# A state-space stage entered in two halves: normalisation around the last expert, two gate blocks behind the step products, step times input on GpSimd

## The chip, the cores and the metric

The kernel runs on one core of one Trainium2 chip. A core has TensorE (PE in the profile, with its weight loads as PEld), VectorE (DVE), ScalarE (ACT), GpSimd (POOL) and SyncE (SP), which issues the DMAs. The metric is the device time of one execution in microseconds; a version's time is the median of several runs.

## What is computed

The reference is a two-layer post-norm decoder on 1024 tokens (8 blocks of 128) of width 256, in float32. Each of six sublayers is `x = layernorm(x + sublayer(x))`: two attentions and a mixture of 16 experts in the first layer; a selective state-space sublayer, an attention over a context and a feed-forward block in the second. The change touches the seam between the expert sublayer and the state-space sublayer, and the latter itself, which is this:

```
xp, z = split(x @ W_in)                      # 256 -> 512 and 512
xc  = silu(conv3(xp) + conv_b)               # along the tokens, channel by channel
dt_in, B, C = split(xc @ W_x)                # 128, 16 and 16 columns
dt  = softplus(dt_in @ W_dt + b_dt)          # the step
h_t = exp(dt_t * A) * h_(t-1) + dt_t * B_t * xc_t     # 16 states for each of 512 channels
y   = (sum over states of h_t * C_t + xc * D) * silu(z)
out = y @ W_out
```

## The kernel before

Every engine has its own instruction stream, written by hand; streams meet only in semaphores (`wait_ge` and `then_inc`). `at(name, n)` is the value that a semaphore has after its n-th event in the stage, and `EVENTS` gives the number of events of each stage. Stage C is the expert sublayer, stage D the state-space sublayer, stage K what follows. PSUM has 8 banks of 128x512, written `PS[:, i, :]` or `bank(i, ...)`.

**Stage C** takes the tokens in two chunks of 512. For an expert and a chunk (one k of 32) TensorE does `hidden` (24 matmuls into banks 0 to 3, L702), VectorE, ScalarE and GpSimd form the activation and its two parts (L1970 to L1982, L1241, L1578), TensorE does `outputs` (24 matmuls, L716, into banks 4 and 5 for the first chunk, 6 and 7 for the second), and VectorE's `accumulate` adds the result, times the gate, to `X` (L1990). The outputs of k are written behind the hidden layer of k + 1. Chunk 0 of the tokens is therefore complete after k = 30, chunk 1 after k = 31. Then come the statistics (`bn_stats` L2018, `bn_aggr` L2021), 1/sqrt(var + eps) as Ln and Exp on ScalarE (`inv_std8`, L1252 and L1254), the normalisation (L2025), 16 transposes on TensorE (L762, two for each token block, into banks 0 to 3) and four copies to `xT` on ScalarE (L1261).

**Stage D** is a loop over two chunks c of 512 tokens. The 512 channels are 4 blocks m of 128. In order on TensorE: 8 matmuls for xp (L772, banks 0 to 3), 8 for z, the gate (L778, banks 4 to 7), 4 for `dt_in` (L784, bank 0), 4 for B and C (L787, bank 3), 4 for the step (L793) and 4 small ones that turn C (L796, bank 7). ScalarE scales xp into `u_c` (L1268), VectorE adds the two neighbours of the convolution (L2038, L2041), ScalarE applies SiLU to it (L1272) and to the four blocks of z, into `sz` (L1275), copies `dt_in` (L1278) and B and C (`bc_rows`, L1280), and works through softplus as Abs, Exp, Ln for each m (L1286, L1288, L1290). VectorE ends softplus (L2049, `dt`), multiplies step by input (L2052, `dtu`), and writes 1e37 into the first token of each block of `dt` (L2055), so that the state starts anew there. SyncE writes B to memory and reads it back to all partitions (`b_rep`, four loads of 1 MB, L436 and L379).

**The state loop** of a chunk has 64 steps i = 4 s + m (16 states s). ScalarE makes the decay exp(A dt) in bank 4 + i % 2 (`decay`, L1298), GpSimd the drive dtu * B (L1599, four buffers, so drive n waits for scan n - 4), VectorE the scan over the tokens (L2066), TensorE turns the state (L808, 4 transposes) and sums over states (L816), with a scaled copy by ScalarE between (L1306). The turn of state s waits for all four scans of s. At the end of a chunk ScalarE and VectorE copy the sums out (L1319, L2070), TensorE turns them back (L829), VectorE adds xc * D (L2073) and multiplies by `sz` (L2077), TensorE applies W_out (L834) and VectorE does residual and statistics.

## Time and profile before

| | |
|---|---|
| time, median of 3 runs | 1431.34 us (1427.98 to 1432.62) |
| time of the profiled execution | 1432.36 us |
| its span | 1430.2 us |
| mean granted clock of TensorE | 0.953 of full speed |
| busy share: PE, DVE, ACT, POOL | 92%, 64%, 53%, 43% |
| last outputs of stage C (L716) begin | 667.11 us |
| first matmul of stage D (L772) begins, chunk 0 and chunk 1 | 681.26 and 823.97 us |
| first transpose of the state loop (L808), chunk 0 and chunk 1 | 723.74 and 864.03 us |

Times in a row are microseconds from the start of the span. A busy share is an average over stages with different limits, so the reading below goes stage by stage.

### The profile page before, as it was taken

The page shows a single profiled execution, that of the slowest core. Times are in us where ns is not written, and L with a number is a line of the kernel's source. Part 1 is how long each engine was busy: PE and PEld are TensorE (multiplying, and loading weights), DVE is VectorE, ACT ScalarE, POOL GpSimd, SP SyncE. Part 2 cuts the span into 40 slices and gives each one's busy share as a digit, 9 for nine tenths or more (in the row PEclk, how much of TensorE's full clock was granted, in tenths as well). Part 3 has the DMA queues.
Part 4 walks back from the last instruction along what each step waited for, and adds up shares of the span by engine and source line. Part 5 has one row for each costly group of instructions (what it writes and reads, how often), then busy time and mean ns, then how long its engine had stood idle before and what let it go on. Part 6 is the DMA issues. An engine that isn't in the chain of part 4 may idle for free. (4 is left out here: it accounts for less than half of the span.)

```text
span 1430.2 us, 23226 instructions
## 1 busy us (share of the span) xinstructions
PE 1311.1 (92%) x6550; PEld 956.8 (67%) x6550; DVE 921.4 (64%) x1653; ACT 762.9 (53%) x1912; POOL 609.1 (43%) x578
## 2 busy tenths in 40 slices
PE   7899999999789999997879878988969999999797
PEld 6688777777578888886345535554536666766487
DVE  4356667777556667666499658956856666666422
ACT  2566566676333333332589458944545555555432
POOL 0334434433135544552099219923424444444322
PEclk8899999999789999999889998999989999999899
DMA  8300024000001111100210020020000000000000
GB/s 324 88 2 0 1 73 191 1 1 0 23 23 45 44 53 57 44 22 0 83 37 1 1 90 30 0 88 0 0 0 1 0 0 1 0 0 1 0 5 25
DMA packets 13892, 48.58 MB, mean 34 GB/s; under 512 B 4304, under 2 KB 5472, under 8 KB 11392
## 3 DMA queue, kind: packets, MB, share of 16 engines
q1 hardware_dynamic: 13824, 47.70, 9.1%
q8 instruction: 39, 0.64, 0.2%
q14 instruction: 29, 0.24, 0.1%
HBM read 46.58 MB, written 1.11 MB: 33 GB/s over the span
## 5 line engine op out<-in xcount | busy, mean ns | idle before, releaser
L1599 POOL TENSOR_TENSOR area_sb<-area_sb 128x512 f32<-128x512 f32 x128 | 162.2, 1291 | 109.5 <-DMA area_sb<-b_rows 99.5
L702 PE MATMUL PS<-parts_sb 128*128 128x512 f32 x768 | 186.7, 400 | 2.8 <-DVE X_sb L2005 2.8
L702 PEld LDWEIGHTS PS<-parts_sb 128*128 128x128 f32 x768 | 145.1, 192 | 35.0 <-DVE X_sb L2005 3.6
L2066 DVE TENSOR_TENSOR_SCAN area_sb<-PS,area_sb 128x512 f32<-128x512 f32 x128 | 153.3, 1222 | 13.7 <-POOL area_sb L1599 5.4
L1578 POOL TENSOR_TENSOR parts_sb<-area_sb,parts_sb 128x512 fp32r<-128x512 f32 x64 | 81.5, 1294 | 149.1 <-ACT parts_sb L1241 149.1
L816 PE MATMUL PS<-area_sb,consts_sb 128*128 128x512 f32 x256 | 131.8, 599 | 0.0
L808 PEld LDWEIGHTS PS<-consts_sb,area_sb 128*128 128x128 f32 x512 | 66.0, 146 | 95.3 <-issue 94.5
L1648 POOL TENSOR_TENSOR area_sb<-area_sb,small_sb 128x1024 f32<-128x1024 f32 x32 | 73.8, 2307 | 119.6 <-DVE small_sb L2152 118.8
L1520 POOL TENSOR_TENSOR area_sb<-area_sb 128x256 f32<-128x256 f32 x65 | 48.1, 741 | 157.7 <-DVE area_sb L1825 157.7
L1235 ACT ACTIVATE area_sb<-area_sb 128x512 f32<-128x512 f32 x64 | 40.4, 632 | 128.6 <-DVE area_sb L1970 128.6
L808 PE MATMUL PS<-consts_sb,area_sb 128*128 128x128 f32 x512 | 79.8, 281 | 29.1 <-DVE area_sb L2066 29.1
L716 PEld LDWEIGHTS PS<-parts_sb 128*128 128x128 f32 x768 | 96.2, 191 | 4.6 <-POOL parts_sb L1578 2.0
L716 PE MATMUL PS<-parts_sb 128*128 128x256 f32 x768 | 97.2, 283 | 1.8 <-POOL parts_sb L1578 1.8
L1306 ACT ACTIVATE area_sb<-PS,area_sb 128x512 f32<-128x512 f32 x128 | 88.0, 687 | 11.4 <-PE PS L808 8.5
L1298 ACT ACTIVATE PS<-area_sb,small_sb 128x512 f32<-128x512 f32 x128 | 87.7, 686 | 11.9 <-DVE area_sb L2057 8.0
L2138 DVE TENSOR_REDUCE small_sb<-PS 128x4 f32<-128x1024 f32 x32 | 39.2, 1225 | 68.4 <-PE PS L922 68.4
L1526 POOL TENSOR_TENSOR area_sb<-area_sb,small_sb 128x512 f32<-128x512 f32 x64 | 66.8, 1043 | 27.8 <-DVE small_sb L1848 27.7
L1990 DVE SCALAR_TENSOR_TENSOR X_sb<-PS,small_sb,X_sb 128x256 f32<-128x256 f32 x128 | 53.1, 478 | 35.7 <-PE PS L716 35.7
L1824 DVE TENSOR_TENSOR area_sb<-PS,small_sb 128x256 f32<-128x256 f32 x65 | 27.6, 425 | 68.6 <-ACT area_sb L1089 67.9
L1405 ACT ACTIVATE area_sb<-PS,small_sb 128x256 f32<-128x256 f32 x128 | 70.5, 564 | 2.1 <-DVE small_sb L2142 2.0
L593 PEld LDWEIGHTS PS<-area_sb 128*128 128x128 f32 x512 | 67.0, 191 | 5.6 <-ACT area_sb L1095 2.4
L593 PE MATMUL PS<-area_sb 128*128 128x128 f32 x512 | 67.8, 275 | 1.7 <-ACT area_sb L1095 1.7
(305 smaller groups left out, 2947.7 us busy)
## 6 DMA issues: line engine op xcount, KB each, us to landing
area_sb<-w SPq DMA_DIRECT2D x16, 512.0 KB, 3.6
area_sb<-b_rows SPq DMA_DIRECT2D x8, 1024.0 KB, 5.7
area_sb<-w SPq DMA_DIRECT2D x16, 256.0 KB, 3.8
area_sb<-a_wqnT SPq DMA_DIRECT2D x1, 2048.0 KB, 11.3
area_sb<-a_wout SPq DMA_DIRECT2D x1, 2048.0 KB, 18.5
area_sb<-b_wo SPq DMA_DIRECT2D x1, 2048.0 KB, 13.3
area_sb<-e_wq SPq DMA_DIRECT2D x1, 2048.0 KB, 12.8
area_sb<-e_wo SPq DMA_DIRECT2D x1, 2048.0 KB, 19.5
```

Source lines behind the costliest of these rows:

```text
L593: ins = mm(bank(2 + g % 2, HG, P)[:, j, :], qT[:, g % 2, j * P:(j + 1) * P], st.keyT[:, b, :], start=True, stop=True)
L702: ins = mm(PS[:, 2 * m + part, :], w[slot][:, kk, cols], t[:, kk, toks], start=kk == 0 and i == 0, stop=kk == KD - 1 and i == 2)
L716: ins = mm(bank(4 + 2 * c + t // 2, 2, D)[:, t % 2, :], x[:, c, m, t * P:(t + 1) * P], w[slot][:, m, :], start=m == 0 and i == 0, stop=m = ...
L808: ins = tr(bank(6 + t % 2, MD, P)[:, m, :], state[:, MD * (s % 2) + m, t * P:(t + 1) * P], ident)
L816: mm(PS[:, t, :], ident, h_scaled[(4 * s + t) % 3], start=s == 0, stop=s == NS - 1).then_inc(sem("D_sum"), 1)
L1298: act.activation(PS[:, 4 + i % 2, :], dt[:, m, :], ACT.Exp, scale=ssm_cols[:, m, 6 + s:7 + s])\
L1306: act.activation(h_scaled[i % 3], PS[:, 6 + t % 2, :], ACT.Copy, scale=c_tok[:, t, s:s + 1])\
L1405: ins = act.activation(probs1[:, slot, j * 256:(j + 1) * 256], PS[:, 2 + j // 2, (j % 2) * 256:(j % 2 + 1) * 256], ACT.Exp, bias=negmax[:, ...
L1578: pool.tensor_tensor(act_lo[:, j % 2, m, :], act_out[:, m, :], act_hi_f[:, j % 2, m, :], ALU.subtract).then_inc(sem("C_al"), 1)
L1599: pool.tensor_tensor(drive[:, m, :], dtu[:, m, :], b_rep[s // 4][:, s % 4, :], ALU.mult)\
L1648: pool.tensor_tensor(p, p, rinv[:, slot, :].unsqueeze(2).broadcast_to([P, HG, 2 * P]), ALU.mult)\
L2066: dve.tensor_tensor_scan(state[:, MD * (s % 2) + m, :], PS[:, 4 + i % 2, :], drive[:, m, :], 0.0, ALU.mult, ALU.add).then_inc(sem("D_h"), 1)
```

## The change

1. **Normalisation in two halves.** VectorE does statistics and normalisation of token blocks 0 to 3 before the last `accumulate`, and those of blocks 4 to 7 behind it. ScalarE's Ln and Exp come in two pairs of width 4. TensorE turns blocks 0 to 3 into banks 0 and 1 right behind the last outputs; chunk 0 of stage D starts on `xT`'s first half. Blocks 4 to 7 are turned into banks 6 and 7 behind the `dt_in` matmuls of chunk 0, and ScalarE copies them behind its copy of `dt_in`.
2. **Two gate blocks later.** Only m = 0 and 1 of the gate stay ahead of `dt_in`. Blocks 2 and 3 (4 matmuls, banks 4 and 5) come behind the turned C; ScalarE copies them plainly into `sz` ahead of the first decay, and applies SiLU to both at the end of the chunk, between two table loads. VectorE waits for that ahead of its product with `sz`.
3. **Step times input on GpSimd.** The product L2052 and the memset L2055 leave VectorE; GpSimd does both (`step_times_input`), one m ahead of its first drives.
4. The loops over the chunks on TensorE, ScalarE and GpSimd are written out instead of run as a hardware loop (VectorE's loop stays).

`EVENTS` changes with it: C's `rs` is 4 instead of 2, D's `e` (which counts `D_sz`) is 3 for each chunk.

```diff
@@ -754,17 +754,21 @@
             experts(NE // 2, last=True)
+            def turn_half(half):
+                for b in range(4 * half, 4 * half + 4):
+                    pe.wait_ge(sem("C_ln"), at("C_ln", b + 1))
+                    to = (6 if half else 0) + b % 4 // 2
+                    for k in range(KD):
+                        ins = tr(PS[:, to, ((b % 2) * KD + k) * P:((b % 2) * KD + k + 1) * P],
+                                 X[:, b, k * P:(k + 1) * P], ident)
+                    ins.then_inc(sem("D_xt"), 1)
             pe.wait_ge(sem("C_lin"), at("C_lin", 4 * NE))
-            pe.wait_ge(sem("C_acc"), at("C_acc", 2 * NE))
-            for b in range(NB):
-                pe.wait_ge(sem("C_ln"), at("C_ln", b + 1))
-                for k in range(KD):
-                    ins = tr(PS[:, b // 2, ((b % 2) * KD + k) * P:((b % 2) * KD + k + 1) * P],
-                             X[:, b, k * P:(k + 1) * P], ident)
-                ins.then_inc(sem("D_xt"), 1)
-            pe.wait_ge(sem("D_xT"), at("D_xT", 4))
+            turn_half(0)
             pe.wait_ge(sem("d_ssm"), 80)
-            with pe.Fori(0, NC_) as c:
+            for c in range(NC_):
+                pe.wait_ge(sem("D_xT"), at("D_xT", 2 * c + 2))
                 pe.wait_ge(sem("D_ye"), at("D_ye", 3 * c))
@@ -773,16 +777,22 @@
                 pe.wait_ge(sem("D_m"), at("D_m", 2 * c))
-                for m in range(MD):
+                def gate_rows(m):
                     for k in range(KD):
-                        ins = mm(PS[:, 4 + m, :], w_in[:, k, DI + m * P:DI + (m + 1) * P],
+                        ins = mm(PS[:, 4 + m % 2, :], w_in[:, k, DI + m * P:DI + (m + 1) * P],
                                  xT[:, k, bass.ds(c * CHUNK, CHUNK)], start=k == 0, stop=k == KD - 1)
                     ins.then_inc(sem("D_zp"), 1)
+                gate_rows(0)
+                gate_rows(1)
                 for k in range(MD):
...
                 ins.then_inc(sem("D_di"), 1)
+                if c == 0:
+                    pe.wait_ge(sem("C_acc"), at("C_acc", 2 * NE))
+                    turn_half(1)
                 for k in range(MD):
@@ -791,11 +801,14 @@
                     mm(PS[:, m, :], w_dt[:, m * P:(m + 1) * P], dt_in, start=True, stop=True).then_inc(sem("D_dtp"), 1)
-                pe.wait_ge(sem("D_sz"), at("D_sz", c + 1))
+                pe.wait_ge(sem("D_xT"), at("D_xT", 4))
                 for t in range(4):
...
                 ins.then_inc(sem("D_ct"), 1)
+                pe.wait_ge(sem("D_sz"), at("D_sz", 3 * c + 1))
+                gate_rows(2)
+                gate_rows(3)
                 def turn_state(s, t):
@@ -1247,20 +1260,25 @@
             nc.scalar.preload_act_table_set("natural_log_exp_and_others")
-            def inv_std8():
-                act.wait_ge(sem("C_v2"), at("C_v2", 2 * NB))
-                act.activation(rstd8, mv8[:, :, 1], ACT.Ln, bias=eps_ln[:, 0:1]).then_inc(sem("C_rs"), 1)
-                act.wait_ge(sem("C_rs"), at("C_rs", 1))
-                act.activation(rstd8, rstd8, ACT.Exp, scale=-0.5).then_inc(sem("C_rs"), 1)
-            inv_std8()
-            for i in range(4):
-                act.wait_ge(sem("D_xt"), at("D_xt", 2 * i + 2))
-                act.activation(xT[:, :, i * 2 * P:(i + 1) * 2 * P].rearrange("p k (b t) -> p b k t", b=2),
-                               bank(i, 2, KD, P), ACT.Copy).then_inc(sem("D_xT"), 1)
-            with act.Fori(0, NC_) as c:
+            def inv_std8(half):
+                four = slice(4 * half, 4 * half + 4)
+                act.wait_ge(sem("C_v2"), at("C_v2", NB * half + NB))
+                act.activation(rstd8[:, four], mv8[:, four, 1], ACT.Ln, bias=eps_ln[:, 0:1]).then_inc(sem("C_rs"), 1)
+                act.wait_ge(sem("C_rs"), at("C_rs", 2 * half + 1))
+                act.activation(rstd8[:, four], rstd8[:, four], ACT.Exp, scale=-0.5).then_inc(sem("C_rs"), 1)
+            def copy_turned(half):
+                for i in (2 * half, 2 * half + 1):
+                    act.wait_ge(sem("D_xt"), at("D_xt", 2 * i + 2))
+                    act.activation(xT[:, :, i * 2 * P:(i + 1) * 2 * P].rearrange("p k (b t) -> p b k t", b=2),
+                                   bank((6 if half else 0) + i % 2, 2, KD, P), ACT.Copy).then_inc(sem("D_xT"), 1)
+            inv_std8(0)
+            copy_turned(0)
+            inv_std8(1)
+            for c in range(NC_):
                 nc.scalar.preload_act_table(ACT.Silu)
@@ -1270,12 +1288,14 @@
                     act.activation(u_c[:, m, :], u_c[:, m, :], ACT.Silu).then_inc(sem("D_uc"), 1)
-                for m in range(MD):
+                for m in range(2):
                     act.wait_ge(sem("D_zp"), at("D_zp", MD * c + m + 1))
...
                 act.activation(dt_in, PS[:, 0, :], ACT.Copy).then_inc(sem("D_ev"), 1)
+                if c == 0:
+                    copy_turned(1)
                 act.wait_ge(sem("D_bc"), at("D_bc", c + 1))
@@ -1306,6 +1326,11 @@
                        .then_inc(sem("D_hs"), 1)
+                for m in (2, 3):
+                    act.wait_ge(sem("D_zp"), at("D_zp", MD * c + m + 1))
+                    ins = act.activation(sz[:, m, :], PS[:, 4 + m % 2, :], ACT.Copy)
+                ins.then_inc(sem("D_sz"), 1)
+                act.wait_ge(sem("D_sz"), at("D_sz", 3 * c + 2))
                 act.wait_ge(sem("D_cc"), at("D_cc", c + 1))
@@ -1317,6 +1342,9 @@
                 act.activation(y_tok[:, 3, :], PS[:, 3, :], ACT.Copy).then_inc(sem("D_ya"), 1)
+                nc.scalar.preload_act_table(ACT.Silu)
+                act.activation(sz[:, 2:4, :], sz[:, 2:4, :], ACT.Silu).then_inc(sem("D_sz"), 1)
+                nc.scalar.preload_act_table_set("natural_log_exp_and_others")
                 act.wait_ge(sem("D_st"), at("D_st", 10 * c + 10))
@@ -1587,14 +1615,23 @@
             experts(NE // 2 - 1, last=True)
-            with pool.Fori(0, NC_) as c:
+            for c in range(NC_):
+                def step_times_input(m):
+                    n = MD * c + m
+                    pool.wait_ge(sem("D_dt"), at("D_dt", n + 1))
+                    pool.wait_ge(sem("D_uc"), at("D_uc", n + 1))
+                    pool.tensor_tensor(dtu[:, m, :], dt[:, m, :], u_c[:, m, :], ALU.mult).then_inc(sem("D_dtu"), 1)
+                    pool.wait_ge(sem("D_dtu"), at("D_dtu", 2 * n + 1))
+                    pool.memset(dt[:, m, :].rearrange("p (b t) -> p b t", b=4)[:, :, 0], 1e37).then_inc(sem("D_dtu"), 1)
+                step_times_input(0)
                 for s in range(NS):
                     for m in range(MD):
                         n = (NS * c + s) * MD + m
+                        if s == 0 and m + 1 < MD:
+                            step_times_input(m + 1)
                         if m == 0 and s % 4 == 0:
                             pool.wait_ge(sem(f"d_brep{s // 4}"), 16 * c + 16)
-                        if s == 0:
-                            pool.wait_ge(sem("D_dtu"), at("D_dtu", 2 * (MD * c + m) + 1))
                         pool.wait_ge(sem("D_h"), at("D_h", n - 3))
@@ -2006,24 +2043,27 @@
                         dve.wait_ge(sem("C_x"), at("C_x", 1))
-                    elif not (last and j > 0):
+                    elif not last:
                         accumulate(k - 1, (j - 1) % 2, 2 * pair + (0 if j >= 1 else -1) + (1 if j > 2 else 0))
...
                 experts(pair)
-            experts(NE // 2, last=True)
-            dve.wait_ge(sem("C_acc"), at("C_acc", 2 * NE))
-            for b in range(NB):
-                dve.bn_stats(stats8[:, b, :], X[:, b, :]).then_inc(sem("C_v2"), 1)
-            dve.wait_ge(sem("C_v2"), at("C_v2", NB))
-            for b in range(NB):
-                dve.bn_aggr(mv8[:, b, :], stats8[:, b, :]).then_inc(sem("C_v2"), 1)
-            dve.wait_ge(sem("C_rs"), at("C_rs", 2))
-            dve.wait_ge(sem("C_v2"), at("C_v2", 2 * NB))
-            for b in range(NB):
-                ts(X[:, b, :], X[:, b, :], mv8[:, b, 0:1], rstd8[:, b:b + 1], ALU.subtract, ALU.mult)\
-                    .then_inc(sem("C_ln"), 1)
+            for half in range(2):
+                four = range(4 * half, 4 * half + 4)
+                if half == 1:
+                    accumulate(2 * NE - 1, 1, NE - 1)
+                dve.wait_ge(sem("C_acc"), at("C_acc", 2 * NE - 1 + half))
+                for b in four:
+                    dve.bn_stats(stats8[:, b, :], X[:, b, :]).then_inc(sem("C_v2"), 1)
+                dve.wait_ge(sem("C_v2"), at("C_v2", NB * half + 4))
+                for b in four:
+                    dve.bn_aggr(mv8[:, b, :], stats8[:, b, :]).then_inc(sem("C_v2"), 1)
+                dve.wait_ge(sem("C_rs"), at("C_rs", 2 * half + 2))
+                dve.wait_ge(sem("C_v2"), at("C_v2", NB * half + 8))
+                for b in four:
+                    ts(X[:, b, :], X[:, b, :], mv8[:, b, 0:1], rstd8[:, b:b + 1], ALU.subtract, ALU.mult)\
+                        .then_inc(sem("C_ln"), 1)
             dve.wait_ge(sem("d_ssm"), 16)
@@ -2048,11 +2088,6 @@
                        .then_inc(sem("D_dt"), 1)
-                    dve.wait_ge(sem("D_dt"), at("D_dt", MD * c + m + 1))
-                    tt(dtu[:, m, :], dt[:, m, :], u_c[:, m, :], ALU.mult).then_inc(sem("D_dtu"), 1)
-                    dve.wait_ge(sem("D_dtu"), at("D_dtu", 2 * n + 1))
-                    dve.memset(dt[:, m, :].rearrange("p (b t) -> p b t", b=4)[:, :, 0], 1e37).then_inc(sem("D_dtu"), 1)
                 dve.wait_ge(sem("D_ct"), at("D_ct", c + 1))
@@ -2072,6 +2107,7 @@
                                              ALU.mult, ALU.add).then_inc(sem("D_rd"), 1)
+                dve.wait_ge(sem("D_sz"), at("D_sz", 3 * c + 3))
                 for m in range(MD):
```

How the change moves instructions is shown at three places (instructions in program order; a name is the array written, an arrow its sources; `PS` is PSUM, `area_sb` the shared working memory of stage D, `small_sb` the one of the statistics; x8 means eight alike in a row). First VectorE from the last expert on, before:

```order
L1990 SCALAR_TENSOR_TENSOR X_sb<-PS,small_sb,X_sb 128x256 x4
L2018 BN_STATS small_sb<-X_sb 128x6 x8
L2021 BN_AGGR small_sb<-small_sb 128x2 x8
L2025 TENSOR_SCALAR X_sb<-X_sb,small_sb 128x256 x8
L2031 TENSOR_SCALAR small_sb<-small_sb 128x4x16
```

and now (L2027 is the accumulation, L2065 the normalisation):

```order
L2058 BN_STATS small_sb<-X_sb 128x6 x4
L2061 BN_AGGR small_sb<-small_sb 128x2 x4
L2065 TENSOR_SCALAR X_sb<-X_sb,small_sb 128x256 x4
L2027 SCALAR_TENSOR_TENSOR X_sb<-PS,small_sb,X_sb 128x256 x4
L2058 BN_STATS small_sb<-X_sb 128x6 x4
L2061 BN_AGGR small_sb<-small_sb 128x2 x4
L2065 TENSOR_SCALAR X_sb<-X_sb,small_sb 128x256 x4
L2071 TENSOR_SCALAR small_sb<-small_sb 128x4x16
```

One half of the statistics now stands ahead of the last accumulation, the other behind it. Second TensorE from the last outputs to the first state, before (register and branch rows left out):

```order
L716 MATMUL PS<-parts_sb 128x256 x24
L762 MATMUL PS<-consts_sb,X_sb 128x128 x16
...
L772 MATMUL PS<-area_sb 128x512 x7
...
L778 MATMUL PS<-area_sb 128x512 x8
...
L787 MATMUL PS<-area_sb 32x512 x4
...
L793 MATMUL PS<-area_sb 128x512 x3
...
L796 MATMUL PS<-consts_sb,area_sb 128x32 x4
```

and now, chunk 0 (L763 are transposes, L776 xp, L783 the gate, L791 `dt_in`, L797 B and C, L803 the step, L806 the turned C):

```order
L716 MATMUL PS<-parts_sb 128x256 x24
L763 MATMUL PS<-consts_sb,X_sb 128x128 x8
L776 MATMUL PS<-area_sb 128x512 x8
L783 MATMUL PS<-area_sb 128x512 x4
L791 MATMUL PS<-area_sb 128x512 x4
L763 MATMUL PS<-consts_sb,X_sb 128x128 x8
L797 MATMUL PS<-area_sb 32x512 x4
L803 MATMUL PS<-area_sb 128x512 x4
L806 MATMUL PS<-consts_sb,area_sb 128x32 x4
L783 MATMUL PS<-area_sb 128x512 x4
```

Ahead of `dt_in` stand 8 transposes and 4 gate matmuls fewer; 8 transposes stand between `dt_in` and B and C, and 4 gate matmuls at the end. Third GpSimd at the head of a chunk, now (L1623 step times input, L1625 the memset, L1636 the drive; before, there were 64 rows of L1599, the drive, alone):

```order
L1623 TENSOR_TENSOR area_sb<-area_sb 128x512
L1625 MEMSET area_sb 128x4
L1623 TENSOR_TENSOR area_sb<-area_sb 128x512
L1625 MEMSET area_sb 128x4
L1636 TENSOR_TENSOR area_sb<-area_sb 128x512
L1623 TENSOR_TENSOR area_sb<-area_sb 128x512
L1625 MEMSET area_sb 128x4
L1636 TENSOR_TENSOR area_sb<-area_sb 128x512
L1623 TENSOR_TENSOR area_sb<-area_sb 128x512
L1625 MEMSET area_sb 128x4
L1636 TENSOR_TENSOR area_sb<-area_sb 128x512 x62
```

The first drive now stands behind two products, and each of the next two behind one more.

## Rows read from the trace of the kernel before

**Rows 1.** The page's first part: busy time, share and instructions of each engine.

```profile
PE 1311.1 (92%) x6550; PEld 956.8 (67%) x6550; DVE 921.4 (64%) x1653; ACT 762.9 (53%) x1912; POOL 609.1 (43%) x578
```

**Rows 2.** Window, state loop: length, busy of each engine, PEclk granted, DMA share, GB/s.

```profile
723.70:809.00 85.30, 84.90 (x384) 50.53 (x384) 74.02 (x63) 78.35 (x124) 71.52 (x58) 0.98 0.00 1
```

**Rows 3.** Timeline, C to D: start, us, engine, line, operation, [idle before, releaser].

```profile
665.53 1.66 DVE L1990 SCALAR_TENSOR_TENSOR X_sb<-PS,small_sb,X_sb 128x256 f32<-128x256 f32 x4 [1.12 <-PE PS L716]
...
667.11 3.14 PE L716 MATMUL PS<-parts_sb 128*128 128x256 f32 x24 [1.82 <-POOL parts_sb L1578]
670.28 1.66 DVE L1990 SCALAR_TENSOR_TENSOR X_sb<-PS,small_sb,X_sb 128x256 f32<-128x256 f32 x4 [3.10 <-PE PS L716]
671.98 2.71 DVE L2018 BATCH_NORM_STATS2 small_sb<-X_sb 128x6 f32<-128x256 f32 x8
674.72 0.65 DVE L2021 BATCH_NORM_AGGREGATE small_sb<-small_sb 128x2 f32<-128x6 f32 x8
...
675.98 2.67 DVE L2025 TENSOR_SCALAR X_sb<-X_sb,small_sb 128x256 f32<-128x256 f32 x8 [0.61 <-ACT small_sb L1254]
...
680.22 0.60 ACT L1261 ACTIVATE area_sb<-PS 128x512 f32<-128x512 f32 x1 [0.26 <-PE PS L762]
```

**Rows 4.** Windows, columns as in rows 2: the idle stretch and the first projections.

```profile
670.30:676.50 6.20, 0.00 (x0) 0.00 (x0) 5.52 (x22) 0.51 (x2) 0.00 (x0) 0.66 0.00 0
...
681.00:686.00 5.00, 4.74 (x6) 2.17 (x7) 0.11 (x1) 1.90 (x2) 0.00 (x0) 0.51 0.00 0
```

**Rows 5.** Timeline of TensorE: xp of both chunks, first state turned, a turning back.

```profile
681.26 9.43 PE L772 MATMUL PS<-area_sb 128*128 x16 [1.08 <-ACT area_sb L1261]
...
723.74 3.08 PE L808 MATMUL PS<-consts_sb,area_sb 128*128 128x128 f32 x12 [14.55 <-DVE area_sb L2066]
...
809.42 1.94 PE L829 MATMUL PS<-consts_sb,area_sb 128*128 128x128 f32 x16 [0.78 <-ACT area_sb L1319]
...
823.97 7.03 PE L772 MATMUL PS<-area_sb 128*128 x16
```

**Rows 6.** Timeline of ScalarE in stage D, both chunks.

```profile
704.58 0.59 ACT L1280 ACTIVATE area_sb<-PS 32x512 f32<-32x512 f32 x1 [2.95 <-PE PS L787]
...
713.61 0.72 ACT L1290 ACTIVATE area_sb<-area_sb,small_sb 128x512 f32<-128x512 f32 x1
...
808.67 0.60 ACT L1319 ACTIVATE area_sb<-PS 128x512 f32<-128x512 f32 x1 [1.89 <-PE PS L816]
...
829.16 1.28 ACT L1264 ACT_TABLE_LOAD   x1 [2.54 <-issue]
...
837.14 0.63 ACT L1272 ACTIVATE area_sb<-area_sb 128x512 f32<-128x512 f32 x1 [0.81 <-DVE area_sb L2041]
```

**Rows 7.** Timeline of VectorE: end of softplus, the state loop, the product with sz.

```profile
708.88 0.68 DVE L2049 SCALAR_TENSOR_TENSOR area_sb<-area_sb 128x512 f32<-128x512 f32 x1
...
712.43 1.16 DVE L2049 SCALAR_TENSOR_TENSOR area_sb<-area_sb 128x512 f32<-128x512 f32 x1 [0.39 <-ACT area_sb L1290]
713.63 1.64 DVE L2052 TENSOR_TENSOR area_sb<-area_sb 128x512 f32<-128x512 f32 x1
...
749.16 4.97 DVE L2066 TENSOR_TENSOR_SCAN area_sb<-PS,area_sb 128x512 f32<-128x512 f32 x4 [0.22 <-POOL area_sb L1599]
...
812.73 2.49 DVE L2077 TENSOR_TENSOR area_sb<-area_sb 128x512 f32<-128x512 f32 x4
```

**Rows 8.** Timeline of GpSimd: first drives of chunk 0, and four in the loop.

```profile
711.69 3.03 POOL L1599 TENSOR_TENSOR area_sb<-area_sb 128x512 f32<-128x512 f32 x2 [44.63 <-DMA area_sb<-b_rows]
...
750.47 5.02 POOL L1599 TENSOR_TENSOR area_sb<-area_sb 128x512 f32<-128x512 f32 x4 [0.18 <-DVE area_sb L2066]
```

**Rows 9.** Groups of GpSimd: count, busy us, mean ns, idle before and its releaser.

```profile
L1657 POOL TENSOR_TENSOR area_sb<-area_sb x6 | 4.4, 727 | 1.2 <-POOL ctxT_sb L1653 1.2
...
L1490 POOL MEMSET X_sb<- 128x256 f32 x1 | 0.3, 311 | 1.2 <-issue 1.2
...
L2301 POOL MEMSET const-float32-1.0<- 128x1 f32 x1 | 0.1, 98 | 0.0
```

More of the change, by code:

```diff
@@ L55 @@
     "B": dict(ATTEND, v=2 * NB, sm=2 * GROUPS, kvp=1, kvt=1, kvr=2, kvc=1, kve=1),
-    "C": dict(y=2 * NE, rs=2, ln=NB, tt=NB, lg=1, gt=1, gb=1, tT=4, gT=1, e=1, th=4, tl=4, t=NB, lgs=1, g=1, x=1),
+    "C": dict(y=2 * NE, rs=4, ln=NB, tt=NB, lg=1, gt=1, gb=1, tT=4, gT=1, e=1, th=4, tl=4, t=NB, lgs=1, g=1, x=1),
     "K": dict(xt=NB, xs=NB, rs=4 * NB, u=2 * NB, xb=NB, q=2 * NB, pv=2 * NB, tab=NB, ss=2 * NB),
@@ L59 @@
     "D": dict(xt=NB, xT=4, ln=NB, m=2 * NC_, st=10 * NC_, rs=2 * NC_, o=2 * NC_, q=NC_, tq=NC_, tp=NS * MD * NC_,
-              pt=NS * MD * NC_, to=MD * NC_, on=3 * NC_, ot=NC_, qabs=NC_, max=NC_, tt=MD * NC_, lg=MD * NC_, gt=NC_, gb=MD * NC_, tT=MD * NC_, gT=MD * NC_, e=NC_, th=NC_,
+              pt=NS * MD * NC_, to=MD * NC_, on=3 * NC_, ot=NC_, qabs=NC_, max=NC_, tt=MD * NC_, lg=MD * NC_, gt=NC_, gb=MD * NC_, tT=MD * NC_, gT=MD * NC_, e=3 * NC_, th=NC_,
               tl=2 * MD * NC_, t=MD * NC_, lgs=MD * NC_, g=MD * NC_, x=MD * NC_),
```

## The prediction

> **What bounds the kernel now.** I read first the page's busy shares: TensorE is busy 92% of the span and no other engine above 64% [rows 1]. A change that adds no TensorE work can therefore only win where TensorE stands still or runs at its low clock, so I looked for its holes between the last expert and the end of stage D, in the timeline and in windows. There are three kinds. At the seam TensorE ends the last outputs at 670.25 and begins xp at 681.26: 11.0 us of accumulate, statistics of all eight blocks, Ln and Exp, normalisation, 16 transposes and four copies, one behind the other [rows 3]. The granted clock is 0.66 in that idle stretch and still 0.51, the lower of the two levels (1.2 of 2.4 GHz), in the first 5 us of stage D [rows 4]; xp takes 9.43 there, and 7.03 in chunk 1, where TensorE comes straight from other matmuls [rows 5]. The third is the hole ahead of the first state: 14.55 us of idling until the fourth scan is done [rows 5], while softplus ends on ScalarE at 714.33 (713.61 + 0.72) [rows 6]. In the state loop behind it TensorE is busy 84.90 of 85.30 us [rows 2]: one state costs it 5.19 us (4.97 + 0.22, the period of VectorE's four scans) against 5.02 for GpSimd's four drives [rows 7, 8]. TensorE sets the pace there; ahead of it, VectorE, ScalarE and GpSimd do.
>
> **Normalisation in halves.** VectorE ends the accumulation of k = 30 at 667.19 and then waits for 3.10 us [rows 3]. Into that wait go half the statistics (2.71 / 2 = 1.36), half the aggregation (0.33), the ScalarE pair (0.61, from 675.37 to 675.98) and half the normalisation (1.33): 3.6 us, so until 670.85, against outputs that end at 670.25. The last accumulation starts 0.6 us later than now. The two last transposes take some 0.25 (1.94 / 16 each, [rows 5]), the hand-over about 0.2, the last copy 0.60, and from its end to the first matmul pass 0.44, as now (680.82 to 681.26). xp begins at about 672.4 instead of 681.26: **8.9 us**. The second half is ready at 670.85 + 1.66 + 1.36 + 0.33 + 0.61 + 1.33 = 676.1. Its transposes are queued behind `dt_in`, at about 686, so 10 us of slack hide it. ScalarE's table load (1.28) then ends near 676.2, before the second block of xp is there.
>
> **The clock.** The idle stretch shrinks from 6.3 to about 1.1 us. TensorE idled 1.82 us ahead of the last outputs, and those took 3.14 for 24 matmuls, the high-clock pace [rows 3]. So I take xp at 7.03: **2.4 us**; the other end is 0.
>
> **Gate blocks.** Half of the gate is 3.5 us (half of 7.0, the same 16 instructions as xp in chunk 1, [rows 5]), ahead of `dt_in` in each chunk; it moves to where TensorE idles for 14.55. **2 x 3.5 = 7.0 us**. This needs `u_c` in time. Chunk 0: xp ends near 679.4, then 0.8 scaling, 1.5 convolution, 0.6 SiLU: 682.4, and `dt_in` begins at 682.9. Chunk 1: `dt_in` would begin at 834.5 and want its fourth block 2.6 later, at 837.1; that block is done at 837.77 [rows 6]: 0.7 too late. But the whole ScalarE chain there starts behind a wait of 2.54 on "issue" at the turn of its loop [rows 6], and the loop is now written out. I take 0, with 0.7 as the other end. The moved blocks are copied by ScalarE behind softplus (2 x 0.60, as L1319 in rows 6), 1.2 us in which GpSimd is the later one anyway.
>
> **Eight transposes on the path.** Blocks 4 to 7 are turned between `dt_in` and B and C: half of 1.94 [rows 5], **-1.0 us**. ScalarE's two copies run beside B and C's 3.6 us of matmuls.
>
> **Step times input on GpSimd.** Count from the end of the last Ln. The four Ln end at -5.8, -3.9, -1.9 and 0, and `dt` of each is there 0.7 later (0.68, [rows 7]). A drive is 1.26 (5.02 / 4, [rows 8]) and a product of this shape the same. The trace has no 128x4 memset on GpSimd; 128x1 took 0.10 and 128x256 took 0.31 [rows 9]. I take 0.10, as 4 elements are nearest to 1. The memset waits for the product's end: such a wait on itself cost 0.2 (1.2 us for 6, [rows 9]). A step is then 1.6. From `dt` 1 at -3.1 GpSimd is never idle: product 1 to -1.5, drive 0 to 0.1 (it starts only when VectorE's `dt` 2 is through, 0.35), product 2 to 2.3 (after `dt` 3 at 0.8), drive 1 to 3.6, product 3 to 5.2, drive 2 to 6.5, drive 3 to 7.8, fourth scan to 9.05, first transpose at 9.1. Now it is 9.41 (714.33 to 723.74). **2 x 0.3 = 0.6 us**. The bounds: no self-wait and no exclusion gives 7.4 (+2.0 a chunk), a memset of 0.31 with twice the self-wait gives 10.3 (-0.9 a chunk).
>
> That VectorE and GpSimd hold each other up is in the rows: L2049 alone is 0.68, beside a drive 1.16, L2052 1.64 instead of about 0.7, and the first two drives need 3.03 instead of 2.5 [rows 7, 8]. The Trainium skill (SBUF — State Buffer, "Who interferes with whom") says that a VectorE operation with two SBUF inputs and a GpSimd operation that reads SBUF exclude each other for their whole length. By that rule the sum is the one below; without it GpSimd's chain would be 1.0 shorter in each chunk and the gain 19.9.
>
> **What stays hidden.** SiLU of the late gate blocks: ScalarE is free at 809.27, table load 1.28, SiLU of 1024 columns at most 2 x 0.63, ready by 811.8; VectorE wants it at 812.73 [rows 6, 7]. Without that cover (a load held for 2.54 as at 829.16) it costs 1.6 a chunk. B's first load arrived at 711.69, 7.1 behind the start of B and C's copy at 704.58 [rows 6, 8]; the first drive now wants it 8.4 behind. In the loop GpSimd starts with less lead: scan 8 of the chunk ends near 9.05 + 5.02 = 14.1 and TensorE wants it at 9.1 + 5.19 = 14.3; from there it gains 0.17 a state.
>
> **Sum.** 8.9 + 2.4 + 7.0 - 1.0 + 0.6 = 17.9 us. From the profiled execution's 1432.36 that is 1414.5. It lies 1.0 above the median of the three runs, so against 1431.34 I forecast **1413.4 us**.
>
> **Rivals.**
> 1. The forecast, 0.63. Its own range is 1410 to 1418: no clock gain (+2.4), GpSimd at its bounds (+2.4 or -3.4), and about 1.5 for the clock at the heads of the state loops.
> 2. TensorE's clock falls all the same at the shorter gap. For: at 670 it fell within the idle stretch [rows 4]. Against: the high-clock outputs behind 1.82 us of idling. 1415.8, chance 0.15.
> 3. GpSimd's head is at its long bound, memset and self-wait dear. Against: short operations of 0.1 [rows 9]. 1413.4 + 2.4 = 1415.8, chance 0.10.
> 4. The covers fail: SiLU late by 1.6 in both chunks, `u_c` late by 0.7. 1413.4 + 3.9 = 1417.3, chance 0.06.
> 5. The seam stays as it is: half 0 isn't through before the outputs end (a weight or a count holds it), and only the gate's 7.0 less 1.0 plus 0.6 is won. Against: VectorE has nothing else queued. 1424.7, chance 0.03.
> 6. Slower: GpSimd becomes the pacemaker of the state loop. Its place is the 128 drives, its price the excess of a drive over TensorE's 1.30. If each took the 1.77 of the second in rows 8 (3.03 - 1.26), that is 60 us, 1474. It ends above no change by 0.3% (4.3 us) from (17.9 + 4.3) / 128 = 0.17, a mean drive of 1.47. Against: in the loop VectorE runs only scans with one input in PSUM, and four drives take 5.02 [rows 8]. Chance 0.03.
>
> **How the numbers follow.** A difference of under 0.3%, 4.3 us, is not to be told from no change. Cases 1 to 5 are all faster by more (case 5 by 6.6, but partial failures around it could fall below 4.3): faster 0.93, same 0.04, slower 0.03. Cases 1 to 4 lie between 1410 and 1418; I widen it to 1408 to 1420 for bounds that add up and for the 2 to 3 us by which runs of one kernel differ, and leave out cases 5 and 6.
>
> **What would show each step.** In the profile of the changed kernel: `bn_stats` x4 at about 667.2 and the last accumulation at about 670.9; the first xp matmul at about 672.4, 16 of them in about 7.0 and a granted clock near 1.00 from there to 690; 8 gate instructions ahead of `dt_in`, 8 transposes behind it, `bc_rows` at about 690.8 instead of 704.58; first transpose of the loop about 14.1 earlier than 723.74 in chunk 0, and 9.1 behind the last Ln in both chunks; chunk 1's interval from xp to the first transpose 36.3 instead of 40.1; state period 5.19 with TensorE never waiting. Wrong would be: TensorE waiting for scans inside the loop, VectorE's product with `sz` waiting for ScalarE, GpSimd's memset far above 0.1, xp at 9.4.

## The result, and the profile after

| | before | changed |
|---|---|---|
| median when first timed | 1431.98 us (1427.98 to 1436.09, 4 runs) | 1409.18 us (1407.83 to 1410.66, 4 runs) |
| median when timed again | 1429.49 us (7 runs) | 1410.72 us (4 runs) |
| ratio, first and again | | 0.9841 (0.9811 to 0.9871) and 0.9868 (0.9849 to 0.9887) |
| span of the profiled execution | 1430.2 us | 1408.9 us |

The change is 19 to 23 us faster; the forecast was 17.9 faster (1413.4 us, range 1408 to 1420). The mechanisms of the seam and of the gate held, the GpSimd term was too small by 1.3 us at the heads of the loops, and the clock term had the right size in the pair of profiles but not the reason given for it. What the experiments behind tell apart is that clock, the loops written out, and the three parts.

The page of the changed kernel answers to [rows 1]: TensorE's busy time falls by 4.6 us though it runs the same 6550 instructions, so some of them ran at a higher clock.

```profile
span 1408.9 us, 22571 instructions
...
PE 1306.5 (93%) x6550; PEld 953.4 (68%) x6550; DVE 912.1 (65%) x1637; ACT 769.4 (55%) x1920; POOL 617.0 (44%) x594
```

The seam, to be laid beside [rows 3] and the first row of [rows 5] (timeline; the last outputs begin 1.25 us later in this execution, at 668.36):

```profile
668.36 3.14 PE L716 MATMUL PS<-parts_sb 128*128 128x256 f32 x24 [1.82 <-POOL parts_sb L1606]
668.47 1.41 DVE L2058 BATCH_NORM_STATS2 small_sb<-X_sb 128x6 f32<-128x256 f32 x4
...
670.90 1.38 DVE L2065 TENSOR_SCALAR X_sb<-X_sb,small_sb 128x256 f32<-128x256 f32 x4 [0.61 <-ACT small_sb L1268]
671.46 1.32 PE L763 MATMUL PS<-consts_sb,X_sb 128*128 128x128 f32 x8
672.17 1.25 ACT L1274 ACTIVATE area_sb<-PS 128x512 f32<-128x512 f32 x2 [1.30 <-PE PS L763]
672.20 1.65 DVE L2027 SCALAR_TENSOR_TENSOR X_sb<-PS,small_sb,X_sb 128x256 f32<-128x256 f32 x4
673.51 7.11 PE L776 MATMUL PS<-area_sb 128*128 128x512 f32 x16 [0.73 <-issue]
```

The first half of the statistics and of the normalisation runs while TensorE does the last outputs; xp begins 5.15 us behind their start instead of 14.15, and takes 7.11 instead of 9.43. Between the transposes and xp TensorE idles 0.73.

The heads of both chunks on TensorE, and the end of a chunk, beside [rows 5]:

```profile
680.46 3.60 PE L783 MATMUL PS<-area_sb 128*128 128x512 f32 x8
...
687.32 1.04 PE L763 MATMUL PS<-consts_sb,X_sb 128*128 128x128 f32 x8
...
696.48 3.70 PE L783 MATMUL PS<-area_sb 128*128 128x512 f32 x8
710.15 3.01 PE L821 MATMUL PS<-consts_sb,area_sb 128*128 128x128 f32 x12 [9.98 <-DVE area_sb L2101]
712.96 1.84 PE L829 MATMUL PS<-area_sb,consts_sb 128*128 128x512 f32 x2
...
802.29 8.86 PE L847 MATMUL PS<-area_sb 128*128 128x256 f32 x32 [3.91 <-DVE area_sb L2113]
810.99 7.03 PE L776 MATMUL PS<-area_sb 128*128 128x512 f32 x16
...
846.65 3.01 PE L821 MATMUL PS<-consts_sb,area_sb 128*128 128x128 f32 x12 [9.95 <-DVE area_sb L2101]
```

The late gate blocks (696.48) lie in the hole, which is still 10 us wide. From xp to the first state it is now 846.65 - 810.99 = 35.7 us in chunk 1, against 40.1 before.

GpSimd behind softplus, beside [rows 8]; the last Ln ends at 701.70 (ScalarE, 700.98 + 0.72):

```profile
697.01 1.27 POOL L1623 TENSOR_TENSOR area_sb<-area_sb 128x512 f32<-128x512 f32 x1 [28.70 <-DVE area_sb L2089]
698.34 0.10 POOL L1625 MEMSET area_sb<- 128x4 f32 x1
...
700.64 1.26 POOL L1636 TENSOR_TENSOR area_sb<-area_sb 128x512 f32<-128x512 f32 x1 [0.29 <-issue]
701.87 1.71 POOL L1623 TENSOR_TENSOR area_sb<-area_sb 128x512 f32<-128x512 f32 x1
703.63 0.10 POOL L1625 MEMSET area_sb<- 128x4 f32 x1
703.69 1.26 POOL L1636 TENSOR_TENSOR area_sb<-area_sb 128x512 f32<-128x512 f32 x1
704.91 1.26 POOL L1623 TENSOR_TENSOR area_sb<-area_sb 128x512 f32<-128x512 f32 x1
706.23 0.10 POOL L1625 MEMSET area_sb<- 128x4 f32 x1
706.29 14.76 POOL L1636 TENSOR_TENSOR area_sb<-area_sb 128x512 f32<-128x512 f32 x12
```

VectorE's last two operations of softplus (`dt` 2 and 3) beside it:

```profile
699.79 0.93 DVE L2089 SCALAR_TENSOR_TENSOR area_sb<-area_sb 128x512 f32<-128x512 f32 x1 [0.96 <-ACT area_sb L1310]
701.73 0.72 DVE L2089 SCALAR_TENSOR_TENSOR area_sb<-area_sb 128x512 f32<-128x512 f32 x1 [1.00 <-ACT area_sb L1310]
```

The memset is 0.10, as taken, but it follows the product after 0.06, not 0.2. The first drive starts at 700.64, 0.3 behind the memset, when `dt` 2 is ending. One product is 1.71, held up by `dt` 3 (L2089 at 701.73). The first transpose comes 8.45 behind the last Ln (8.43 in chunk 1); before it was 9.41.

### The profile page after: what moved, and what is told of

It is laid out like the page before. It is cut to its first block and busy times, and to the rows that moved or that the text cites. A ratio compares the mean times of both kernels' runs of the same rounds, so it can differ in the third digit from the quotient of the medians.

```text
span 1408.9 us, 22571 instructions
## 1 busy us (share of the span) xinstructions
PE 1306.5 (93%) x6550; PEld 953.4 (68%) x6550; DVE 912.1 (65%) x1637; ACT 769.4 (55%) x1920; POOL 617.0 (44%) x594
## 5 line engine op out<-in xcount | busy, mean ns | idle before, releaser
L1636 POOL TENSOR_TENSOR area_sb<-area_sb 128x512 f32<-128x512 f32 x128 | 158.8, 1276 | 2.3 <-DVE area_sb L2101 1.9
L829 PE MATMUL PS<-area_sb,consts_sb 128*128 128x512 f32 x256 | 132.0, 600 | 0.0
L2027 DVE SCALAR_TENSOR_TENSOR X_sb<-PS,small_sb,X_sb 128x256 f32<-128x256 f32 x128 | 53.1, 477 | 32.6 <-PE PS L716 32.6
## 6 DMA issues: line engine op xcount, KB each, us to landing
area_sb<-e_wq SPq DMA_DIRECT2D x1, 2048.0 KB, 13.5
```

Of the source, the lines that this page charges most:

```text
L829: mm(PS[:, t, :], ident, h_scaled[(4 * s + t) % 3], start=s == 0, stop=s == NS - 1).then_inc(sem("D_sum"), 1)
L1636: pool.tensor_tensor(drive[:, m, :], dtu[:, m, :], b_rep[s // 4][:, s % 4, :], ALU.mult)\
```

## The experiments

The yardstick in the profiles is the stretch from the start of the last outputs to the first transpose of stage K, which holds all of the change. "Head" is the time from the end of the last Ln to the first transpose, "loop" from there to the turning back (L829 in the kernel before), W_out the 32 matmul instructions at a chunk's end; two numbers are chunks 0 and 1.

| kernel | stretch | xp behind outputs, its length | head | loop | W_out of chunk 0 |
|---|---|---|---|---|---|
| before, three profiles | 304.6, 304.7, 302.3 | 14.2, 14.2, 14.0; 9.4, 9.4, 7.1 | 9.4, 9.4 | 85.7, 87.2 (third: 87.2, 85.8) | 8.9, 8.9, 9.8 |
| changed, two profiles | 284.2, 284.5 | 5.2; 7.1, 7.1 | 8.5, 8.4 | 86.3, 86.3 (second: 86.5, 86.4) | 8.9, 8.9 |
| halves undone | 291.5 | 13.5; 7.1 | 8.5, 8.4 | 86.1, 86.2 | 8.9 |
| gate undone | 291.6 | 5.2; 7.1 | 8.5, 8.4 | 86.6, 86.5 | 8.9 |
| product on VectorE | 285.5 | 5.1; 7.1 | 9.3, 9.6 | 86.2, 85.7 | 8.9 |
| before, loops written out | 299.0 | 13.5; 7.1 | 9.3, 9.3 | 85.7, 85.6 | 8.9 |
| two products on each | 284.1 | 5.2; 7.1 | 7.7, 7.6 | 86.8, 86.6 | 9.6 |

**Halves undone.** VectorE, ScalarE and TensorE normalise, turn and copy all eight blocks behind the last accumulation again; the rest is the change.

```diff
-            turn_half(0)
+            pe.wait_ge(sem("C_acc"), at("C_acc", 2 * NE))
+            for b in range(NB):
...
-                if c == 0:
...
-                    turn_half(1)
...
-                    copy_turned(1)
```

> The change with its first part undone: one normalisation of eight blocks behind the last accumulation, 16 transposes, four copies, as before. Theory A (the sum of the prediction, with the seam as its largest term): xp of chunk 0 begins 14.2 us behind the start of the last outputs instead of 5.15, takes 9.4 instead of 7.1, and the 8 transposes (1.0) leave the path: 10.3 us slower than the change, about 1419.5, so about 12 faster than before. Chunk 1 is unaffected: 35.7 from xp to the first transpose. Theory B (the seam is worth little and the surplus over the forecast comes from elsewhere, from the written-out loops or the clock): less than 7 slower than the change.

Measured: 1418.38 us (1417.20 to 1419.56), ratio to before 0.9912 (0.9895 to 0.9930). The first part is worth 7.7 to 9.2 us against the two medians of the change, and 7.0 to 7.3 in the profiles. That is below the 10.3 expected, and the row says why: xp takes 7.13 here although TensorE idled for the same 6.29 us.

```profile
668.60 3.13 PE L716 MATMUL PS<-parts_sb 128*128 128x256 f32 x24 [1.82 <-POOL parts_sb L1592]
678.03 3.43 PE L762 MATMUL PS<-consts_sb,X_sb 128*128 128x128 f32 x16 [6.29 <-DVE X_sb L2048]
682.14 7.13 PE L772 MATMUL PS<-area_sb 128*128 128x512 f32 x16 [0.69 <-ACT area_sb L1267]
```

Without the clock term the seam is worth 13.54 - 5.15 = 8.4, less the eight transposes, 1.0. Theory A holds for the size of the seam and fails for the clock.

**Gate undone.** All four gate blocks stand ahead of `dt_in`, all SiLUs behind xp's, no table loads at the end. Two waits move with them, as the gate needs banks 6 and 7 again: for the last accumulation ahead of the gate, and for the SiLUs ahead of the second eight transposes.

```diff
-                gate_rows(0)
-                gate_rows(1)
+                for m in range(MD):
+                    gate_rows(m)
...
-                gate_rows(2)
-                gate_rows(3)
```

> The change with its second part undone: all four gate blocks ahead of dt_in, SiLU at once, no table loads at the chunk's end; the blocks 4 to 7 of the tokens are then turned behind those SiLUs. Theory A: 3.5 us a chunk come back, xp to first transpose 39.1 in chunk 1 instead of 35.7, in all 7.0 slower than the change, about 1416. Theory B (the gate was hidden behind the convolution and SiLU of xp): under 3 us slower.

Measured: 1417.81 us (1416.82 to 1419.84), ratio 0.9910 (0.9892 to 0.9927). 7.1 to 8.6 us slower than the change, 7.1 to 7.4 in the stretch; chunk 1 from xp to the first transpose is 855.29 - 816.19 = 39.1, as expected:

```profile
816.19 7.03 PE L776 MATMUL PS<-area_sb 128*128 128x512 f32 x16
823.06 7.03 PE L784 MATMUL PS<-area_sb 128*128 128x512 f32 x16
...
855.29 3.01 PE L820 MATMUL PS<-consts_sb,area_sb 128*128 128x128 f32 x12 [13.59 <-DVE area_sb L2092]
```

Theory A; the gate was on the path in full.

**Product on VectorE.** L2052 and L2055 of before, back on VectorE.

```diff
-                step_times_input(0)
...
+                    tt(dtu[:, m, :], dt[:, m, :], u_c[:, m, :], ALU.mult).then_inc(sem("D_dtu"), 1)
...
+                    dve.memset(dt[:, m, :].rearrange("p (b t) -> p b t", b=4)[:, :, 0], 1e37).then_inc(sem("D_dtu"), 1)
```

> The change with its third part undone: product and memset on VectorE again. The profile of the change has the first transpose 8.45 behind the last Ln, before it was 9.41. Theory A: that 1.0 comes back in each chunk, 2.0 slower, about 1411.2. Rival (the order of the head on GpSimd gains nothing, its shorter head comes from the written-out loop without register instructions): the first transpose stays at 8.5 to 8.8 behind the last Ln, and the time is that of the change, 1409 to 1410.

Measured: 1409.83 us (1409.42 to 1412.90, 4 runs), ratio 0.9852 (0.9833 to 0.9871), not to be told from the change. In the profile the heads are 0.9 and 1.1 longer, as Theory A has it (the written-out loop alone shortens them by 0.1 only: 9.3 in the kernel below), but the loops are 0.1 to 0.3 and 0.6 to 0.7 shorter. Of the 2.0 us 1.0 to 1.3 is left in the stretch.

**Only the loops written out**, in the kernel before:

```diff
-            with pe.Fori(0, NC_) as c:
+            for c in range(NC_):
```

and the same on ScalarE and GpSimd.

> The kernel before with nothing but the three chunk loops of TensorE, ScalarE and GpSimd written out. Theory A: no gain, 1431 to 1432: the 2.54 us on issue ahead of chunk 1's table load goes, but in the kernel before nothing waits for that chain. Theory B (the 4.9 us that the change gained beyond the forecast come from the written-out loops): 1427 to 1428.

Measured: 1429.29 us (1424.95 to 1432.44, 11 runs), ratio 0.9992 (0.9978 to 1.0006): no gain that can be shown, so the surplus does not come from there. Its rows show what there is: xp begins 0.4 to 0.6 earlier behind the outputs, each head is 0.1 shorter, and ScalarE's wait ahead of chunk 1's table load is gone. Whether the gate's full length would have been won in chunk 1 with that wait in place was not run. Its profile is a quick one (span 1423.6), because xp, both loops and W_out all ran at the better of the clocks that the table shows.

**The kernel before, profiled again, twice.**

> A second profile of the kernel before, for the clock. Theory A (the prediction's: an idle stretch of 6.3 us is what makes xp of chunk 0 slow): xp takes 9.4 again. Theory C (which matmuls run at the low clock changes from execution to execution, since the kernel with nothing but written-out loops had the same 6 us of idling and xp in 7.13): xp takes something else, between 7.0 and 9.4, and the span is shorter by what it saves.

> A third profile of the kernel before, as the second. Theory A: xp 9.4 in all three. Theory C: it differs between profiles, and so do the first 4 us of the two state loops and the W_out matmuls (8.9 or 9.8).

Measured: 1433.96 and 1429.27 us, one run each. The second profile has the slow xp again, the third does not, at the same idle time:

```profile
676.39 3.45 PE L762 MATMUL PS<-consts_sb,X_sb 128*128 128x128 f32 x16 [6.29 <-DVE X_sb L2025]
680.92 7.13 PE L772 MATMUL PS<-area_sb 128*128 x16 [1.08 <-ACT area_sb L1261]
```

But its chunk 0 loop takes 87.2 and W_out 9.78. Theory C holds: behind the same wait of 6.29 us the low clock lasts nearly to the end of the transposes in one execution, and through the first five to six of the 16 instructions of xp in the others. From 683 to 684 us, inside xp, the granted clock is 0.50 in the first profile and 1.00 in the third:

```profile
683.00:684.00 1.00, 1.00 (x3) 0.35 (x2) 0.00 (x0) 0.00 (x0) 0.00 (x0) 0.50 0.00 0
683.00:684.00 1.00, 1.00 (x3) 0.38 (x2) 0.25 (x1) 0.72 (x1) 0.00 (x0) 1.00 0.00 0
```

**The change, again.**

> The changed kernel again, against the kernel before on the same chip. Theory A (stage D alone gains 20.4 in the profile, 17.9 plus 1.3 at the heads of the loops plus 1.2 of clock): a median 19 to 21 below that of the kernel before, and not 22.8; from the last outputs to stage K 284 to 285. Theory C for the clock: that interval is steady to 0.5 and xp is 7.1, as its gap of about 1 us is too short to lower the clock in any phase.

Measured: 1410.72 us (1408.36 to 1413.56), against 1429.49 for before: 18.8 us, a little under the 19 to 21 of theory A, and the stretch 284.5, as it said. Two profiles of the change agree to 0.3 us; three of before lie 2.4 apart. On their mean (303.9) the change gains 19.5 in the stretch.

**Two products on each engine**: 0 and 1 on VectorE, 2 and 3 on GpSimd ahead of their drives.

```diff
-                step_times_input(0)
...
-                        if s == 0 and m + 1 < MD:
-                            step_times_input(m + 1)
+                        if s == 0 and m > 1:
+                            step_times_input(m)
...
+                    if m in (0, 1):
...
+                        tt(dtu[:, m, :], dt[:, m, :], u_c[:, m, :], ALU.mult).then_inc(sem("D_dtu"), 1)
```

> The change with products 0 and 1 of step times input (and their memsets) on VectorE, which waits for ScalarE's Ln in that time while GpSimd still waits for B, and products 2 and 3 on GpSimd, each ahead of its drive. Theory A (GpSimd's chain of four products and four drives sets the first transpose, 8.45 behind the last Ln; taking two products and two memsets of 1.4 to 1.5 off it ahead of the last Ln leaves six operations): 7.0 to 7.3 behind the last Ln, 1.2 to 1.5 faster a chunk, 2 to 3 us faster than the change, 1406 to 1407. Rival (the scans follow ScalarE's decays, or what is won at the head is lost in the loop because GpSimd has less lead): no faster than the change, 1409.

Measured: 1412.55 us (1411.81 to 1414.33), ratio 0.9884 (0.9867 to 0.9900): not faster than the change. The heads are 0.8 shorter, where 1.2 to 1.5 was expected, and nothing of it reaches the end of the stage: the loops are 0.2 to 0.5 longer and W_out of chunk 0 took 9.61.

The loops differ by the clock alone. The granted clock over the first 10 us of a loop (windows, columns of [rows 2]: chunk 0 and 1 of before, chunk 0 of the change, chunk 1 with the product on VectorE, chunk 0 with two products on each engine):

```profile
723.74:733.74 10.00, 10.00 (x44) 6.69 (x45) 9.40 (x9) 9.34 (x16) 10.00 (x9) 0.84 0.01 2
864.03:874.03 10.00, 9.99 (x37) 6.55 (x38) 8.18 (x8) 8.13 (x14) 9.03 (x9) 0.69 0.00 0
710.15:720.15 10.00, 10.00 (x41) 6.46 (x42) 9.37 (x8) 9.12 (x15) 10.00 (x9) 0.78 0.01 2
849.93:859.93 10.00, 10.00 (x44) 6.72 (x45) 9.49 (x9) 9.46 (x16) 10.00 (x9) 0.84 0.01 2
708.19:718.19 10.00, 10.00 (x38) 6.58 (x39) 8.89 (x8) 8.63 (x14) 10.00 (x9) 0.73 0.01 2
```

A mean of 0.84 over 10 us is 3.2 us at the lower level (0.50), 0.78 is 4.4, 0.73 is 5.4 and 0.69 is 6.2. The loops take 85.7, 86.3, 86.8 and 87.2. In all 22 loops without spare matmuls at their head, the length less half of the time at the lower level is 84.1 (84.05 to 84.11), and TensorE waits for nobody in them until the 0.78 ahead of the turning back. So less lead of GpSimd costs these loops nothing. What is not shown is that an earlier head brings a longer time at the lower level: two loops of one kernel, before, had 3.2 and 6.2 behind the same wait of 14.55.

**Spare matmuls in TensorE's holes.** Four kernels issue matmuls whose result nobody reads, so that TensorE doesn't idle: in the seam of the kernel before, at the loop heads of the change, there and ahead of W_out, and these two sets with two products on each engine.

```diff
+                for _ in range(20):
+                    mm(PS[:, 6, :], ident, xT[:, 0, 0:CHUNK], start=True, stop=True)
```

(16 of 384 columns in the seam, 8 of 512 ahead of W_out.)

> The kernel before with 16 spare matmuls (384 columns, into a free bank, read by nobody) behind the last outputs, in the 6.3 us in which TensorE waits for the normalisation. Theory A (the idle stretch lowers the clock, and xp of chunk 0 takes 9.4 in two profiles of three because of it): granted clock 1.00 through the seam, transposes 1.9 to 2.9 instead of 3.65, xp 7.0 to 7.1, the first transpose of the loop 53.5 to 54.2 behind the last outputs as in the third profile of before; 2.4 us less than the profiles with the slow xp, 1 to 2.4 in the median. Theory C (the clock at the seam follows something other than TensorE's idling): xp 9.4 in spite of it.

> The change with 20 spare matmuls of 512 columns (8.6 us, into bank 6) behind the late gate blocks, in the 10 us in which TensorE waits for the first four scans. Theory C (what the earlier first transpose wins is partly given back since the loop's head runs at the low clock: 4.4 us at 0.50 behind the first transpose, loop 86.3 to 86.5 against 85.7 in the written-out kernel before): granted clock 1.00 from the first transpose on, loop 85.1 to 85.7, 0.8 to 1.3 a chunk, 1.6 to 2.6 in all, 1407 to 1408. Rival (the head of the loop is paced by ScalarE and VectorE, the clock costs nothing there): loop 86.3 as it is, time as the change.

> As the kernel with busy heads, and also 8 spare matmuls (3.4 us, bank 0) behind the transposes at a chunk's end, in the 3.9 us in which TensorE waits for the product with sz. W_out takes 8.86 or 9.79 there; 32 of 256 columns at the high clock are 6.9. Theory C: W_out 7.0, 1.9 a chunk and 3.8 in all, on top of the busy heads: 1403 to 1405. Rival: W_out stays at 8.9.

> The kernel with two products on VectorE and two on GpSimd, whose first transpose comes 0.8 earlier but whose time was not shorter, with both sets of spare matmuls. Theory C (the earlier head was eaten by the low clock): 1.5 faster than the same with four products on GpSimd, 1402 to 1403. Rival (less lead of GpSimd ate it): equal to it within 0.5 in the stage's interval, with TensorE waiting for scans in the first states.

Measured: 1432.31 us, ratio 1.0000 (0.9986 to 1.0014); 1422.91, 0.9937 (0.9920 to 0.9955); 1425.65, 0.9957 (0.9943 to 0.9971); 1426.19, 0.9969 (0.9955 to 0.9982). All missed their times, for a reason of mine: I had counted a spare matmul at the length of one of its two instructions. 20 took 17.3 us in a hole of 10, 16 took 10.5 in one of 6.3, 8 took 7.0 in one of 3.9, and each set made TensorE late. What they show of the clock stands all the same. In the seam the 16 transposes behind the spare matmuls took 1.91, against 3.42 to 3.65 in the five profiles with the wait of 6.29. With the heads busy (timeline, and a window with the columns of [rows 2]):

```profile
703.28 17.33 PE L813 MATMUL PS<-area_sb,consts_sb 128*128 128x512 f32 x40
720.45 1.04 PE L823 MATMUL PS<-consts_sb,area_sb 128*128 128x128 f32 x8
```

```profile
720.45:807.00 86.55, 85.22 (x400) 50.77 (x399) 72.79 (x63) 79.58 (x125) 67.45 (x54) 1.00 0.00 1
```

The first transpose is 7 us late (15.5 behind the last Ln), but the loop then takes 85.0 in both chunks and all three kernels, against 86.3 to 86.5 in the change, whose first transposes run at the lower level:

```profile
708.00:710.00 2.00, 0.00 (x0) 0.00 (x0) 2.00 (x2) 0.69 (x1) 2.00 (x3) 0.50 0.00 0
710.00:712.00 2.00, 1.85 (x8) 1.57 (x8) 2.00 (x3) 1.39 (x3) 2.00 (x2) 0.50 0.00 0
712.00:714.00 2.00, 2.00 (x7) 1.44 (x7) 1.93 (x3) 2.00 (x4) 2.00 (x3) 0.50 0.02 4
714.00:716.00 2.00, 2.00 (x9) 0.88 (x8) 1.59 (x2) 1.68 (x4) 2.00 (x2) 0.85 0.00 0
```

And with the end of a chunk busy W_out takes 7.07 in all four chunks of two kernels instead of 8.86 or more. It begins 2.8 late (8.65 behind the turning back instead of 5.85), so it ends 1.0 later than in the change:

```profile
802.37 7.03 PE L847 MATMUL PS<-area_sb,consts_sb 128*128 128x512 f32 x16
809.24 7.07 PE L851 MATMUL PS<-area_sb 128*128 128x256 f32 x32
816.14 7.03 PE L776 MATMUL PS<-area_sb 128*128 128x512 f32 x16
```

These loops have nothing at the lower level and are still not 84.1 but 85.0: TensorE waits 0.55 more in them (86.55 less 85.22, of which 0.78 is the wait ahead of the turning back that every kernel has). So a high clock at the head brought 1.3 to 1.5 here, of the 2.2 to 2.4 that half of the change's 4.4 to 4.8 us would be, and some of that can be the longer lead of the other engines, which had 7 us more for their first operations. How much stays open, as does what holes filled to their width are worth (10 spare matmuls at a head, 4 ahead of W_out); neither was run. The seam of before, filled, had xp at 7.13 but 2.3 us later, so B and C were copied 37.46 behind the outputs, as before (704.58 - 667.11 = 37.47). The kernel with two products on each engine and the one with four on GpSimd are alike in these runs, since both are late by the spare matmuls: nothing follows on that.

No kernel of these beats the change.

## Where the prediction was right and where wrong, step by step

- **Halves, 8.9 us.** xp begins 9.0 earlier. Right; of it 0.6 come with the written-out loop and the faster transposes, as xp begins at 13.5 without the halves, too (halves undone), and not at 14.2.
- **The clock at xp, 2.4 us.** This is the step that failed, though its number came out (9.43 to 7.11), which was luck of the profile: the idle stretch does not by itself make xp slow. In one of three profiles of before, and in two other kernels with the same 6 us of idling, it took 7.1. The term is 0 or 2.3 by the execution; what the change brings is that xp was at the high clock in all eight profiles of kernels with the halves.
- **Gate, 7.0 us.** The table shows 7.1 to 7.4 for undoing it, the gate's own rows 2 x 3.4. Right, and `u_c` was in time in chunk 1: the wait of 2.54 ahead of its table load is gone (813.43 + 0.20 to 813.65). It is gone with the loop written out alone, too.
- **Transposes, -1.0.** 1.04 (L763 at 687.32). Right.
- **GpSimd, 0.6 us.** Mis-sized: the heads gained 0.96 and 0.96, 1.9 in all. Up to the end of the first drive the sum is right: 0.1 behind the last Ln, measured 0.2, with a wait of 0.29 ahead of it where I had 0.35. The 0.65 lie behind it. I had taken the wait of the memset on its product at 0.2 from an operation on another shape, and it is 0.06, twice in the chain that counts. I had product 2 wait 0.7 for VectorE's `dt` 3, and it was held up by 0.44. The rule of the Trainium skill (SBUF — State Buffer, "Who interferes with whom") shows in that row: 1.71 instead of 1.27 beside VectorE's L2089, which has two SBUF inputs. And I had rounded a drive to 1.3, and they follow each other by 1.23 (14.76 / 12), three times. But 0.7 to 1.0 of the gain go again inside the loops, as undoing the product shows, so the term is worth 1.0 to 1.3. They go by the clock: in those two loops the lower level lasted 4.2 and 3.3 us, against 4.4 to 4.8 in the change.
- **What stays hidden.** SiLU of the late blocks ended at 798.67, VectorE wanted it at 799.75: 1.1 of slack, 0.9 forecast. Right. TensorE never waited inside the loop; what it lost there was the low clock of the head.
- **The surplus.** 17.9 forecast, 20.4 in the pair of profiles: 1.3 of the heads, 0.9 of the loop of chunk 1, which ran slower in that profile of before (87.2 against 85.7 and 85.8), and 0.9 of its W_out (9.79 against 8.86), less 0.6 of the loop of chunk 0. The last three are clock: the loops by the account above, and W_out was 8.86 in one chunk and 9.8 in the other in each profile of before. On the mean of three profiles 19.5 remain, and the repeated timing gave 18.8. 22.8 in the first timing is more than the change does. The three parts undone one by one are worth 7.0 to 7.3, 7.1 to 7.4 and 1.0 to 1.3 in the stretch, 15 to 16 of the 19.5. The rest is mostly what only the profiles of before have in some places: the slow xp (2.3 in two of three), the slow W_out (0.9), and some 0.8 that the written-out loops gain at seam and heads.

## What to carry to other kernels

Where TensorE stands still behind a chain of vector work at a seam, split the chain by halves and start on the first: this was worth 7 to 9 us of 1430, and moving 3.5 us of matmuls into an existing hole was worth its full length, twice. Work moved to a third engine ahead of a loop won 2.0 us at the loop's head and 1.0 to 1.3 in the whole stretch, as the first 3 to 5 us of the loop run at the lower clock, and for how long differs: judge such a move by the whole stretch. Profile the kernel before more than once before a clock term goes into a sum: three profiles of one kernel differed by 2.4 us in a stretch of 304.
